# A graph network on one core: the product that weights eight place one-hots of a permutation turn, on GpSimd instead of VectorE

**Profile.** How to read it: one execution, slowest core, us unless ns; L and a number is a source line. 1 busy time by engine, 2 the same in 40 slices (tenths; PEclk the granted TensorE clock), 3 DMA queues, 4 the chain that set the end, 5 groups by cost and what they waited for, 6 DMA issues and landing times. The chain is left out here.

```text
span 5386.5 us, 59243 instructions
## 1 busy us (share of the span) xinstructions
PE 3718.5 (69%) x16822; PEld 2361.8 (44%) x16824; DVE 2380.0 (44%) x3820; ACT 922.3 (17%) x2618; POOL 2036.8 (38%) x2228
## 2 busy tenths in 40 slices
PE   7979667989999899998844554454574433433359
PEld 3545323645444455555424444444452333322345
DVE  8979893167777211222533333333342322211131
ACT  5848482410001311112000000000000000000011
POOL 0000111056664110100344665666416466666621
PEclk8979898999999999998865556555566755655579
DMA  3000157178886554645441111111124211111105
GB/s 126 0 1 0 61 201 237 57 236 269 266 269 203 176 178 144 220 151 184 150 144 52 44 45 37 43 45 45 34 74 143 90 47 46 45 45 47 46 25 177
DMA packets 168585, 593.27 MB, mean 110 GB/s; under 512 B 47568, under 2 KB 59441, under 8 KB 168060
## 3 DMA queue, kind: packets, MB, share of 16 engines
q0 software_dynamic: 97200, 308.78, 18.3%
q1 hardware_dynamic: 70854, 282.16, 14.6%
q10 hardware_dynamic: 390, 0.60, 0.0%
HBM read 445.10 MB, written 146.27 MB: 110 GB/s over the span
## 5 line engine op out<-in xcount | busy, mean ns | idle before, releaser
L2173 PE MATMUL ps_sum_rgcn<-gathered_rgcn,select_sum_rgcn 128*128 x3328 | 975.3, 429 | 654.9 <-issue 616.1
L2173 PEld LDWEIGHTS ps_sum_rgcn<-gathered_rgcn,select_sum_rgcn 128*128 128x128 f32 x3328 | 748.2, 296 | 738.5 <-issue 736.0
L2090 POOL DMA_INDIRECT gathered_rgcn<-by_dst,row x782 | 737.7, 943 | 423.7 <-issue 217.9
L2090 POOL DMA_INDIRECT gathered_rgcn<-by_src,row x558 | 526.4, 943 | 415.5 <-issue 152.4
L698 PE MATMUL ps_sum_arma<-gathered_sum_arma,select_sum_arma 128*128 128x384 f32 x1664 | 569.0, 495 | 59.5 <-DMA gathered_sum_arma<-arma,other 28.2
L684 POOL DMA_INDIRECT gathered_sum_arma<-arma,other x416 | 393.7, 946 | 448.2 <-POOLq L766 225.1
L1644 PE MATMUL ps_sum_arma<-pair_counts_sum_arma,parts_sum_arma 128*128 128x448 f16 x2625 | 520.6, 354 | 5.1 <-DMA pair_counts_sum_arma<-pairs 5.1
L2249 DVE TENSOR_TENSOR select_sum_rgcn<-one_hot_sum_rgcn,ps_coef_sum_rgcn 128x2048 f32<-128x2048 bf16 x52 | 119.0, 2288 | 769.3 <-PE ps_sum_rgcn L2173 462.1
L698 PEld LDWEIGHTS ps_sum_arma<-gathered_sum_arma,select_sum_arma 128*128 128x128 f32 x1664 | 304.9, 191 | 323.5 <-issue 138.6
L733 DVE TENSOR_TENSOR acc_arma_end<-acc_arma_end,ps_sum_arma 128x768 f32 x416 | 397.0, 954 | 110.5 <-PE ps_sum_arma L698 79.1
L2099 PE MATMUL ps_turn_sum_rgcn<-ident,one_hot_sum_rgcn 128*128 128x128 bf16 x832 | 242.8, 299 | 274.3 <-issue 251.8
(11 more groups left out here) (435 smaller groups left out, 5194.0 us busy)
## 6 DMA issues: line engine op xcount, KB each, us to landing
pair_counts_sum_arma<-pairs SPq DMA_DIRECT2D x125, 800.0 KB, 4.4
by_src<-rows_rgcn_tables SPq DMA_DIRECT2D x50, 576.0 KB
by_dst<-rows_rgcn_tables SPq DMA_DIRECT2D x50, 576.0 KB
exact<-whole_pairs SPq DMA_DIRECT2D x25, 800.0 KB, 3.4
pairs<-whole_pairs POOLq DMA_DIRECT2D x25, 800.0 KB, 5.2
pair_counts_sum_x<-pairs SPq DMA_DIRECT2D x25, 800.0 KB, 4.5
pair_counts_sum_gcn<-pairs SPq DMA_DIRECT2D x25, 800.0 KB, 4.4
air_counts_sum_neighbour<-pairs SPq DMA_DIRECT2D x25, 800.0 KB, 4.4
```

The lines of the kernel that those rows point to most:

```text
L2090: nc.gpsimd.indirect_dma_start(got[:, n % PLACES, :], None, table, bass.IndirectOffsetOnAxis(ap=o.row[:, n % C:n % C + 1], axis=0)).then_i ...
L2173: nc.tensor.matmul(ps[:, bass.ds(slot, P)], select[:, parity, u, :], rows[:, bass.ds(place, D)], start=False, stop=False, skip_group_check ...
```

**Old kernel.**

| what | before |
|---|---|
| median of 3 runs | 5376.45 us |
| the profiled execution | 5387.78 us, its span 5386.5 us |
| PE busy | 3718.5 us (69%) |
| DVE busy | 2380.0 us (44%) |
| ACT busy | 922.3 us (17%) |
| POOL busy | 2036.8 us (38%) |

**Reference program.**

```python
edge_index = jnp.stack([src, dst])          # 50000 edges, already sorted by dst
x = _layernorm(x + _L0_gnn_ref(x, edge_index, ...))               # four ARMA sums
x = _layernorm(x + _L1_gnn_ref(x, edge_index, W, b))              # GCN sum
x = _layernorm(x + _L2_gnn_ref(edge_index, edge_type_9, x, ...))  # typed sums, both directions
x = _layernorm(x + _L3_gnn_ref(x, edge_index, ...))               # neighbour sum

# in each layer, in this or a like form:
msg = h[src] * norm[:, None]
agg = jax.ops.segment_sum(msg, dst, num_segments=n)
```

**Modification.** The product `high = place * high_in` for the first eight columns of a turn leaves VectorE's stream and becomes the only instruction of a new GpSimd loop over the turns. GpSimd waits for `placed` and signals a new semaphore `raised`; TensorE waits for it beside `made` at the start of a turn. Shapes, types and the number of products stay as they were.

```diff
--- before.py
+++ after.py
@@ -414,7 +414,8 @@
         self.chunk, self.place, self.high, self.low, self.local, self.group = (
             c.sb(f"{name}_one_hot", [P, 2, U // 2, w, 2], FP16)
             for name, w in (("chunk", C), ("place", P), ("high", P), ("low", P), ("local", P), ("group", self.G)))
-        self.placed, self.made, self.weighted, self.moved = c.sems("placed", "made", "weighted", "moved")
+        self.placed, self.made, self.weighted, self.moved, self.raised = c.sems(
+            "placed", "made", "weighted", "moved", "raised")
 
     def turns(self, engine, turn):
 
@@ -431,16 +432,27 @@
         with Stage(nc, f"permute{o.key}") as c:
             block = c.block()
 
+            def columns(i, values, w, n=U):
+                return values[e, bass.ds(i * U, n)].rearrange("p (a b) -> p a b", b=2)[:, :, None, :].to_broadcast(
+                    [self.rows, n // 2, w, 2])
+
+            @block.gpsimd
+            def _(gp):
+                def turn(i, parity):
+
+                    gp.wait_ge(self.placed, i + 1)
+                    nc.gpsimd.tensor_tensor(self.high[e, parity, 0:self.WEIGHED // 2, :, :],
+                                            self.place[e, parity, 0:self.WEIGHED // 2, :, :],
+                                            columns(i, o.high_in, P, self.WEIGHED), ALU.mult).then_inc(self.raised, 1)
+
+                self.turns(gp, turn)
+
             @block.vector
             def _(dve):
                 def turn(i, parity):
 
-                    def columns(values, w, n=U):
-                        return values[e, bass.ds(i * U, n)].rearrange("p (a b) -> p a b", b=2)[:, :, None, :].to_broadcast(
-                            [self.rows, n // 2, w, 2])
-
                     def compare(target, values, w):
-                        return nc.vector.tensor_tensor(target[e, parity, :, :, :], columns(values, w),
+                        return nc.vector.tensor_tensor(target[e, parity, :, :, :], columns(i, values, w),
                                                        k.steps[e, None, 0:w, :].to_broadcast([self.rows, U // 2, w, 2]),
                                                        ALU.is_equal)
 
@@ -448,10 +460,6 @@
                     compare(self.place, o.slot_in, P).then_inc(self.placed, 1)
                     compare(self.chunk, o.chunk_in, C)
                     compare(self.local, o.local_in, P)
-                    dve.wait_ge(self.placed, i + 1)
-                    nc.vector.tensor_tensor(self.high[e, parity, 0:self.WEIGHED // 2, :, :],
-                                            self.place[e, parity, 0:self.WEIGHED // 2, :, :],
-                                            columns(o.high_in, P, self.WEIGHED), ALU.mult)
                     compare(self.group, o.group_in, self.G).then_inc(self.made, 1)
 
                 self.turns(dve, turn)
@@ -477,6 +485,7 @@
                 def turn(i, parity):
 
                     pe.wait_ge(self.made, i + 1)
+                    pe.wait_ge(self.raised, i + 1)
                     for u in range(U):
                         pair, at = divmod(u, 2)
                         chunk = self.chunk[e, parity, pair, :, at]
```

**Outcome.** New time over old: 1.0099, so slower.

| what | before | after |
|---|---|---|
| median | 5384.34 us (10 runs) | 5439.36 us (10 runs, 5430.6 to 5446.89) |
| ratio | | 1.0099, 95% interval 1.0085 to 1.0114 |
| the profiled execution, its span | 5387.78 us, 5386.5 us | 5443.23 us, 5441.9 us |
| first permutation (25 turns) | 219.4 us | 245.1 us |
| second permutation (26 turns) | 227.7 us | 254.6 us |

The change made the kernel 55.0 us slower (5439.36 - 5384.34). Forecast were 5470 us, in a range of 5395 to 5640.

The account below looks back on a forecast made before the run. VectorE was taken to bound the permutations: 7.75 us a turn plus 2.4 us for GpSimd's product is 10.15 us, 1.8 more than before, times 51 turns +92 us. Predicted 5470 us, range 5395 to 5640.

Parts of the forecast that it names:

- VectorE sets the pace of the permutations: In the permutations VectorE works without a gap, 8.35 us a turn, while TensorE waits 0.9 us a turn.
- The removal is worth 0.60 us a turn: Taking the product out of VectorE's stream shortens an undisturbed turn from 8.35 to 7.75 us.
- TensorE needs 7.45 us a turn, so with the product gone VectorE still sets the pace, at 7.75 us: In the permutations, TensorE's 7.45 us a turn stays below VectorE's undisturbed 7.75 us.
- The rival of the forecast, both engines undisturbed: Product hides behind the compares following place; 31 us saved, 5346 us; chance of faster by over 0.5%: 0.10.
- The two engines take turns: GpSimd's product makes VectorE stand still, so a permutation turn is 7.75 us plus the product.
- The product costs VectorE 2.4 us: Estimated length of GpSimd's 1024-element product, added to each permutation turn: 10.15 us a turn.
- The bounds: Length of GpSimd's product, from ramps: 1.5 us (plain) to 5.7 us (written in pairs), giving +46 to +260 us.
- 51 turns times the difference: Over both permutations, 1.8 us more a turn times 51 turns gives +92 us.

**Why the prediction was right, and where its steps missed.**

The main cause: VectorE and GpSimd do not read SBUF side by side here. GpSimd's product waits for the end of the VectorE compare under way, and then the next compare stands 1.70 us while the product runs. That it is the reading: four fills on GpSimd, which read nothing, left the compares at 3.63 and 1.22 us, and copies of VectorE out of PSUM left four products at 7.44 us, as with VectorE idle. Each turn VectorE was rid of 0.60 us and got 1.70 us back, 1.10 us more a turn (8.35 to 9.45 us measured). VectorE sets the pace in the permutations, so it all counts: the two permutations grew by 52.6 us, and the kernel by 55.0 us.

- *VectorE sets the pace of the permutations.* Right. A turn of VectorE had no gaps before and has none now, and TensorE's wait for the last compare of a turn rose from 22.7 to 49.9 us in one sort.
- *The removal is worth 0.60 us a turn.* Right for VectorE: with the product left out on both engines its undisturbed turn is 7.76 us against 8.35.
- *TensorE needs 7.45 us a turn, so with the product gone VectorE still sets the pace, at 7.75 us.* The number is near by luck. It came from 22.7 us of waiting shared among 25 turns, and 7.6 us of that is the one wait before the first turn; the other 24 give (22.7 - 7.6) / 24 = 0.63 us and would make it 7.72. But with the next turn ready in time TensorE began a column every 0.47 us, also from one turn to the next (eight columns from 75.37 to 79.12 us), 7.50 us for sixteen: the waits leave out a part of what a stop costs it. The conclusion missed. Without the product on either engine turns took 7.76 and 7.95 us alternately and the two permutations were 26.5 us shorter, not 31. A half of the one-hot tiles is filled by VectorE (7.83 us) and then used by TensorE (7.75 us, with its start), and 0.13 us later VectorE may fill it again; this makes 15.71 us for two turns, 0.19 more than VectorE alone needs. The rival of the forecast, both engines undisturbed, would so have ended near 26.5 us faster, an estimate from that run. The forecast itself was not touched: at 9.45 us a turn VectorE is the slower one by far.
- *The two engines take turns.* Right; it was expected from two SBUF operands and no gaps in VectorE's stream, without a row of before that shows it. With the two compares behind place exchanged, the other one grew by 1.70 us and the kernel took the same time (ratio to before 1.0109, against 1.0099). With the product made twice, two compares grew by 1.70 us each, and the turn came to 11.15 us.
- *The product costs VectorE 2.4 us.* This is the term that was mis-sized; it was a guess between two bounds. It holds VectorE up 1.70 us, and alone it takes 1.86 us. With 1.70 the forecast's own sum is 7.75 + 1.70 = 9.45 us, which is the turn measured, and 51 turns give 56 us instead of 92. The bounds had been 1.5 and 5.7 us; the upper one, from a ramp written in pairs, had no bearing: the product in pairs with a broadcast value took 1.86 us and a product of two plain tiles 2.09 us.
- *51 turns times the difference.* 51 x 1.10 = 56.1 us against 52.6 measured in the permutations. At the start of each sort VectorE, two turns ahead, waits for TensorE once: in the first sort it took 10.65 us before from the second turn's first compare to the third's, 2.30 more than a turn, and 10.04 us after, 0.59 more than a turn. That gives back 1.7 us, and the same place of the second sort 1.8 us (10.64 and 9.94 us); 56.1 - 3.5 is 52.6 us. The rest of the 55.0 us lies within the scatter of the stretches that were not changed, where 5.3 us went one way and 7.3 us the other.

The Trainium skill ("SBUF — State Buffer", section "SBUF: two separate sides") says that VectorE and GpSimd share one port pair, that whoever starts first has it for a whole instruction, and that a VectorE operation with two SBUF inputs meets only GpSimd operations that read SBUF. The runs agree: whole instructions alternated (with the product made twice a turn each one lengthened the compare behind it by 1.70 us), and fills, which read no SBUF, left the compares at 3.63 us. The Trainium skill ("GPSIMD Engine Reference", section 3.1) has about 2.6 cycles an element, measured with an fp32 add of two operands, and a clock of 1.2 GHz; 1024 elements would be an estimated 2.2 us, and by it a turn would be 9.95 us. The run has 1.86 us, and the measurement decides.

**What to carry to other kernels.**

Work moved from a VectorE that is never idle to an idle GpSimd did not leave VectorE here, since both read SBUF: what counted is how long GpSimd made VectorE stand against what the work had cost VectorE (1.70 against 0.60 us). A GpSimd instruction's length in the trace holds its wait for VectorE's instruction, so read its price where the next VectorE instruction is longer than its shape takes elsewhere. To get an engine's own time, do not share out its waits; look for a stretch in which it is fed without a stop, and take the distance of its instructions there (7.50 us a turn here, where the waits gave 7.45 or 7.72). And with tiles in two halves, check the way of one half too: the two engines' turns and the handing over, added up, must fit into two turns of the faster plan.

**What the runs showed of the hardware.**

- A waiting instruction is shown as busy on both engines: the same product has a record of 5.11 us behind a compare of 3.61 us, of 2.71 us behind one of 1.21 us, and of 1.89 us with VectorE idle. VectorE shows no idle time while it stands.
- VectorE is held up 1.70 us by a product, while four products in a row with VectorE idle take 1.86 us each.
- GpSimd gets its turn between two VectorE instructions even when these follow each other without a gap: four products queued beside a full VectorE stream met four compares in a row.
- On GpSimd an operation with one SBUF operand and a constant took longer than the product of two: 10.97 us for four against 7.44 us, same 1024 elements of fp16. A fill took 0.91 us (3.62 us for four).
- One-operand compares of VectorE on fp16 take turns with GpSimd as well: four products beside two of them took 9.94 instead of 7.44 us. Both compares had one product in front: 2.83 us for 3600 elements and 3.58 us for 6656, a slope of 0.245 ns an element. Less 0.88 us for the 3600 elements and 0.14 us of start-up (what the two-operand compares have, from 1.21 us for 2048 and 3.61 us for 6656 elements), 1.8 us are left, an estimate of the time it stood.
